# A graph network on one core: scatters and gathers of the last stage alternate tile by tile

## The chip, the cores and the metric

The kernel runs on one core of a Trainium2 chip. A core has five engines with a queue each: TensorE (PE), VectorE (DVE), ScalarE (ACT), GpSimd (POOL) and SyncE (SP). SP issues the plain DMAs; POOL issues the indirect ones, whose row numbers come from a table on the chip. The metric is device time in microseconds (us), the median of several runs. The profile is of one execution, taken by the hardware profiler.

## The reference

Two graph layers over 100000 nodes of 128 features and 25000 edges, each followed by a residual and a layer norm:

```python
x = _layernorm(x + _L0_gnn_ref(x, edge_index, 100000, W), axis=-1)
x = _layernorm(x + _L1_gnn_ref(x, edge_attr_128, edge_weight, src, dst, W1, b1, W2, b2, W3, b3), axis=-1)
```

The first layer is a softmax over the edges that share a destination. The second, which is the kernel's last stage, is:

```python
bf = jnp.exp(-gamma * (dist[:, None] - muk) ** 2)
bf = _ssp(bf @ W1 + b1)
bf = _ssp(bf @ W2 + b2)
cut = _smooth_cutoff(dist)[:, None]
msg = h[src] * edge_feat * bf * cut
node_h = jax.ops.segment_prod(msg, dst, num_segments=N)
return _ssp(node_h @ W3 + b3)
```

`h[src]` is a gather of node rows. Only rows that are some edge's destination change by the product; these are written again at the end, by a scatter.

## The kernel before, in words

The host pads the edges, sorted by destination, to 196 tiles of 128 edges. Four tiles are a quad (`QUAD`), so there are 49 quads (`NQ`).

The first stages (to about 589 us) normalise all 100000 rows, write them to `out`, and compute the first layer's rows, `node_rows` in DRAM. The last stage works on the edges, quad by quad, as a pipeline that each engine runs in its own order (`step_b` of each engine). In its step `i`, VectorE:

- takes statistics of the rows gathered for quad `i` (`row_stats`, L1002 and L1003), with parts of the running product of quad `i-2` in between (L980, L985, L987; the scan L991 a little later);
- computes the hidden layer of quad `i-1` (`hidden`, L1013) and, at L1048, the last small factor of the output rows of quad `i-4`. L1048 comes once per step and serves as the mark of a round below;
- finishes the rows of quad `i-3` (`finish_rows`, L928, L933, L939), normalises half of the gathered rows of quad `i` (L962), multiplies by the edge attributes (`modulate`, L972) and makes the filters of quad `i-1` (`filters`, L1019).

ScalarE's L1221 writes the finished rows of quad `i-4` into the buffer `o[s]`, one of two, and counts up `row_ready`. Before it writes, it waits until all scatters that read this buffer two quads ago have landed (`scattered[s]`). The logarithms of both hidden layers (L1159, L1163, L1165) stand around L1221 on ScalarE, in a fixed order.

POOL runs one unrolled loop. It starts with the gathers of quads 0 to 2 (`LEAD = 3`). Then, in its step `i`, it scatters the rows of quad `k = i-5` from `o[s]` to `out`, and gathers the rows of quad `i+3` into `G`. Each tile is an indirect DMA of its own (128 rows of 512 bytes): `gather` (L463, counts up `row_in`) and the scatter (L506, counts up `scattered[s]`). Ahead of four scatters stand the waits for `row_ready` and for the scatters of two quads ago; ahead of four gathers the wait for the gathers of two quads ago (`wait_past`). No scheduler is involved: each engine's order is the order in which the code is written.

Of the kernel before, what the change touches and what calls it, by code (L numbers as in the profile page):

```python
# [6 lines left out]
QUAD = 4  # L7
# [16 lines left out]
def wait_past(eng, sem, value):  # L24

    if not isinstance(value, int) or value > 0:
        eng.wait_ge(sem, value)
# [68 lines left out]
def gnn_kernel(nc, x, src_tiles, dst_tiles, next_tiles, weight_tiles, src_flat, dst_flat, weight_flat, attr,  # L96
# [7 lines left out]
    NQ = NT // QUAD  # L104
# [7 lines left out]
    node_rows = nc.dram_tensor("node_rows", [NT * P, F], F32).ap()  # L112
# [4 lines left out]
    with ctx:  # L117
        def sb(name, shape, dt=F32):
            return ctx.enter_context(nc.sbuf_tensor(name, shape, dt))
# [4 lines left out]
        def sem2(name):  # L124
            return [sem(name + "_0"), sem(name + "_1")]


        G = sb("gathered", [P, NT, F])
# [4 lines left out]
        row_idx = sb("row_idx", [P, NT], I32)  # L133
# [149 lines left out]
        row_in, scattered = sem2("row_in"), sem2("scattered")  # L283
# [172 lines left out]
        @block.gpsimd  # L456
        def _(pool):
            last_node = nc.gpsimd.snap(nc.gpsimd.to_reg(N - 1))
            last_row = nc.gpsimd.snap(nc.gpsimd.to_reg(NT * P - 1))
            pool.wait_ge(idx_in, 16)  # L460

            def gather(dst, table, idx, t, bound, s):
                nc.gpsimd.indirect_dma_start(dst, None, table, bass.IndirectOffsetOnAxis(ap=idx[:, t:t + 1], axis=0),  # L463
                                             bounds_check=bound, oob_is_err=False).then_inc(s, 16)

            def gather_sources(q):
                wait_past(pool, g_in[q % 2], 64 * (q // 2))
                for t in range(QUAD * q, QUAD * q + QUAD):
                    gather(G[:, t, :], x, src_i, t, last_node, g_in[q % 2])

            for q in range(NQ):
                gather_sources(q)

            def gather_nodes(q):
                if q == XD_SETUP:
                    pool.wait_ge(find_setup, 1)
                if q == XD_FIND:
                    pool.wait_ge(found, 2 * NQ)
                wait_past(pool, u_ready, q - XD + 1)
                wait_past(pool, xd_in[q % XD], 64 * (q // XD))  # L480
                for j in range(QUAD):
                    gather(xd[q % XD][:, j, :], x, out_idx, QUAD * q + j, last_node, xd_in[q % XD])

            pool.wait_ge(idx_ready, 1)
            for q in range(NQ):
                gather_nodes(q)
            pool.wait_ge(rows_found, 1)
            pool.wait_ge(a_stored, 1)

            def gather_rows(q):  # L490
                wait_past(pool, row_in[q % 2], 64 * (q // 2))
                for t in range(QUAD * q, QUAD * q + QUAD):
                    gather(G[:, t, :], node_rows, row_idx, t, last_row, row_in[q % 2])

            LEAD = 3
            for q in range(LEAD):
                gather_rows(q)
            for i in range(NQ + 5):
                k = i - 5
                if k >= 0:  # L500
                    s = k % 2
                    pool.wait_ge(row_ready, k + 1)
                    wait_past(pool, scattered[s], 64 * (k // 2))
                    for j in range(QUAD):
                        t = QUAD * k + j
                        nc.gpsimd.indirect_dma_start(  # L506
                            out, bass.IndirectOffsetOnAxis(ap=out_idx[:, t:t + 1], axis=0), o[s][:, j, :], None,
                            bounds_check=last_node, oob_is_err=False).then_inc(scattered[s], 16)
                if i + LEAD < NQ:
                    gather_rows(i + LEAD)  # L510
            for s in range(2):
                pool.wait_ge(scattered[s], 64 * ((NQ + 1 - s) // 2))

# [897 lines left out]
```

## Time and profile before

| | us |
|---|---|
| median of 3 runs | 1149.96 |
| lowest, highest | 1149.63, 1150.77 |
| the profiled execution | 1149.28 |
| its span, first to last instruction | 1147.50 |
| last stage begins on POOL | 588.94 |
| first scatter | 638.15 |
| last scatter | 1138.37 |

The span is 1.78 us shorter than the time of the same execution. A row of a timeline gives the start, the length, engine, line and operation, what is written from what, and, in brackets, the time for which the engine was idle before it and what ended that. On VectorE and ScalarE the lengths of neighbours overlap by some 0.06 to 0.1 us, so distances between starts tell how long a round takes. On POOL a row is the time in which an indirect DMA is prepared and issued, not that in which its data moves.

### The profile page before, as it was taken

The page shows a single profiled execution, that of the slowest core. Times are in us where ns is not written, and L with a number is a line of the kernel's source. Part 1 is how long each engine was busy: PE and PEld are TensorE (multiplying, and loading weights), DVE is VectorE, ACT ScalarE, POOL GpSimd, SP SyncE. Part 2 cuts the span into 40 slices and gives each one's busy share as a digit, 9 for nine tenths or more (in the row PEclk, how much of TensorE's full clock was granted, in tenths as well). Part 3 has the DMA queues.
Part 4 walks back from the last instruction along what each step waited for, and adds up shares of the span by engine and source line. Part 5 has one row for each costly group of instructions (what it writes and reads, how often), then busy time and mean ns, then how long its engine had stood idle before and what let it go on. Part 6 is the DMA issues. An engine that isn't in the chain of part 4 may idle for free.

```text
span 1147.5 us, 21377 instructions
## 1 busy us (share of the span) xinstructions
PE 688.6 (60%) x2844; PEld 364.3 (32%) x2913; DVE 1072.6 (93%) x4731; ACT 974.2 (85%) x3781; POOL 805.9 (70%) x788
## 2 busy tenths in 40 slices
PE   0577777777467777777826555555555555555550
PEld 0333333333233333333313332332332332233230
DVE  8999999999889999999938999999999999999993
ACT  1599999999579999999947998998998899899882
POOL 6777767777747777777037677777777777777644
PEclk9999999999789999999966668668767767866875
DMA  6588888888479999999853443443544444354320
GB/s 175 161 272 285 285 270 271 291 279 256 146 240 345 335 342 342 337 344 342 284 163 101 118 116 104 131 127 114 126 138 117 122 138 127 113 136 133 118 78 29
DMA packets 160924, 228.08 MB, mean 199 GB/s; under 512 B 22496, under 2 KB 103104, under 8 KB 160854
## 3 DMA queue, kind: packets, MB, share of 16 engines
q1 hardware_dynamic: 135766, 191.14, 50.8%
q0 software_dynamic: 25088, 36.32, 12.5%
q14 instruction: 64, 0.52, 0.2%
q8 instruction: 6, 0.10, 0.0%
HBM read 165.39 MB, written 77.09 MB: 211 GB/s over the span
## 4 chain that ended last, share of the span: by engine, by line
POOL 30%; DVE 23%; ACT 21%; issue 20%; PE 3%; DMA 1%; SPq 1%; ACTq 1%; DVEq 0%; POOLq 0%; another core or an unknown queue 0%
POOL out_dram L506 17%; POOL gathered L463 13%; ACT work L1119 9%; ACT ajunk L1095 8%; DVE work L541 6%; DVE junk L733 4%; DVE junk L745 2%; DVE work L723 2%; PE bank L1250 1%; ACT work L1086 1%; ACT work L1085 1%; ACT work L1102 1%; DVE work L844 0%; DVE tile L737 0%; DVE work L681 0%
## 5 line engine op out<-in xcount | busy, mean ns | idle before, releaser
L1250 PE MATMUL bank<-work,ident 128*128 128x512 f32 x392 | 219.3, 642 | 105.2 <-ACT work L1119 90.6
L463 POOL DMA_INDIRECT gathered<-node_rows,row_idx x196 | 206.0, 1051 | 104.2 <-issue 60.7
L506 POOL DMA_INDIRECT out_dram<-work,out_idx x196 | 197.8, 1009 | 85.9 <-issue 57.3
L463 POOL DMA_INDIRECT gathered<-in_x,src_i x196 | 204.4, 1043 | 68.0 <-issue 60.9
L463 POOL DMA_INDIRECT work<-in_x,out_idx x196 | 197.4, 1007 | 75.1 <-issue 53.7
L1352 PE MATMUL bank<-work,w2s 128*128 128x512 f32 x98 | 100.7, 1131 | 212.0 <-DVE work L1013 212.0
L1119 ACT ACTIVATE work<-bank,work 128x128 f32<-128x128 f32 x784 | 221.1, 417 | 2.3 <-DVE work L688 0.4
L1095 ACT ACTIVATE ajunk<-bank 128x128 f32<-128x128 f32 x784 | 204.0, 290 | 21.4 <-ACT work L1086 12.0
L1095 ACT ACTIVATION_READ_ACCUMULATOR ajunk<-bank 128x1 f32 x784 | 173.6, 221 | 0.0
L541 DVE BATCH_NORM_STATS2 work<-work 128x6 f32<-128x128 f32 x784 | 172.1, 279 | 0.1
L1250 PEld LDWEIGHTS bank<-work,ident 128*128 128x128 f32 x392 | 63.5, 192 | 168.4 <-ACT work L1119 95.1
L1165 ACT ACTIVATE work<-work,ones 128x512 f32<-128x512 f32 x147 | 105.8, 720 | 1.7
L1356 PE MATMUL bank<-work,w1s 128*128 128x512 f32 x98 | 91.1, 1034 | 17.8 <-ACT work L1214 17.8
L1352 PEld LDWEIGHTS bank<-work,w2s 128*128 128x128 f32 x98 | 23.8, 302 | 225.1 <-DVE work L1013 126.5
L1163 ACT ACTIVATE work<-work 128x512 f32<-128x512 f32 x147 | 91.6, 623 | 1.7
L1363 PEld LDWEIGHTS bank<-w3s,work 128*128 128x128 f32 x392 | 73.7, 262 | 34.2 <-issue 30.7
L1221 ACT ACTIVATE work<-work 128x128 f32<-128x128 f32 x196 | 80.0, 479 | 1.8 <-DVE work L1048 1.8
L1363 PE MATMUL bank<-w3s,work 128*128 128x128 f32 x392 | 69.1, 336 | 8.3 <-DVE work L991 4.6
L1002 DVE BATCH_NORM_STATS2 work<-gathered 128x6 f32<-128x128 f32 x196 | 54.8, 279 | 13.7 <-DMA gathered<-node_rows,row_idx 13.7
L733 DVE SCALAR_TENSOR_TENSOR junk<-bank,src_code,iota 128x128 f32<-128x128 f32 x196 | 63.4, 343 | 0.0
L991 DVE TENSOR_TENSOR_SCAN work<-work 128x512 f32<-128x512 f32 x49 | 62.5, 1275 | 0.0
L844 DVE TENSOR_TENSOR_SCAN work<-work,bank 128x512 f32<-128x512 f32 x49 | 62.0, 1266 | 0.0
(206 smaller groups left out, 1802.2 us busy)
## 6 DMA issues: line engine op xcount, KB each, us to landing
work<-in_x SPq DMA_DIRECT2D x98, 512.0 KB
out_dram<-work SPq DMA_DIRECT2D x97, 512.0 KB
work<-decay_flat SPq DMA_DIRECT2D x49, 256.0 KB
node_rows<-work SPq DMA_DIRECT2D x49, 256.0 KB, 4.7
work<-in_weight_flat SPq DMA_DIRECT2D x49, 256.0 KB, 4.3
work<-cont_flat SPq DMA_DIRECT2D x49, 256.0 KB, 3.8
work<-in_attr SPq DMA_DIRECT2D x48, 256.0 KB, 2.9
gathered<-node_rows SPq DMA_DIRECT2D x47, 256.0 KB, 3.0
```

What stands on the lines that cost most here:

```text
L463: nc.gpsimd.indirect_dma_start(dst, None, table, bass.IndirectOffsetOnAxis(ap=idx[:, t:t + 1], axis=0), bounds_check=bound, oob_is_err=Fal ...
L506: nc.gpsimd.indirect_dma_start(out, bass.IndirectOffsetOnAxis(ap=out_idx[:, t:t + 1], axis=0), o[s][:, j, :], None, bounds_check=last_node ...
L541: ins = v.bn_stats(st[i // 2 % 2][:, i % 2 * OCT + j, :], xo[i % 4][:, j, :])
L733: cf.add(v.scalar_tensor_tensor(junk[:, j % 2, :], codes, src_code[:, bass.ds(QUAD * q + j, 1)], iota[:, :], ALU.is_equal, ALU.mult, accum ...
L1095: qs_c.add(a(ajunk[:, j % 2, :], D[s][j // QUAD][:, (j % QUAD) * P:(j % QUAD + 1) * P], ACT.Square, accum_out=qsum[s][:, j:j + 1]))
L1119: ins = a(oo[s][:, j, :], D[s][b][:, (j % QUAD) * P:(j % QUAD + 1) * P], ACT.Copy, scale=scale[s][:, j:j + 1])
L1163: chain.add(a(l, l, ACT.Exp, scale=-1.0))
L1165: chain.add(a(l, l, ACT.Ln, bias=one))
L1250: mm(D[s][b][:, :], ident[:, :], xo[k][:, QUAD * b:QUAD * (b + 1), :], start=True, stop=False)
L1352: mm(Z2[qs][:, :], w2[:, :], h1, start=True, stop=True).then_inc(z2_done, 1)
L1356: mm(Z1[s][:, :], w1[:, :], e0, start=True, stop=True).then_inc(z1_done, 1)
L1363: ins = mm(Z3[qs][:, j * P:(j + 1) * P], prod[qs][:, j * P:(j + 1) * P], w3[:, :], start=False, stop=(j == QUAD - 1))
```

## The change

The four gathers of a step are no longer issued after its four scatters: tile `j` is scattered, then tile `j` of the other quad gathered. The wait ahead of the gathers stands ahead of the first of them, after the first scatter. The gathers before the first scatter and the scatters of the last eight quads keep their order.

```diff
@@ -487,27 +487,29 @@
             pool.wait_ge(rows_found, 1)
             pool.wait_ge(a_stored, 1)
 
-            def gather_rows(q):
-                wait_past(pool, row_in[q % 2], 64 * (q // 2))
-                for t in range(QUAD * q, QUAD * q + QUAD):
-                    gather(G[:, t, :], node_rows, row_idx, t, last_row, row_in[q % 2])
+            def gather_rows(q, j):
+                if j == 0:
+                    wait_past(pool, row_in[q % 2], 64 * (q // 2))
+                t = QUAD * q + j
+                gather(G[:, t, :], node_rows, row_idx, t, last_row, row_in[q % 2])
 
             LEAD = 3
-            for q in range(LEAD):
-                gather_rows(q)
+            for t in range(QUAD * LEAD):
+                gather_rows(t // QUAD, t % QUAD)
             for i in range(NQ + 5):
                 k = i - 5
                 if k >= 0:
                     s = k % 2
                     pool.wait_ge(row_ready, k + 1)
                     wait_past(pool, scattered[s], 64 * (k // 2))
-                    for j in range(QUAD):
+                for j in range(QUAD):
+                    if k >= 0:
                         t = QUAD * k + j
                         nc.gpsimd.indirect_dma_start(
                             out, bass.IndirectOffsetOnAxis(ap=out_idx[:, t:t + 1], axis=0), o[s][:, j, :], None,
                             bounds_check=last_node, oob_is_err=False).then_inc(scattered[s], 16)
-                if i + LEAD < NQ:
-                    gather_rows(i + LEAD)
+                    if i + LEAD < NQ:
+                        gather_rows(i + LEAD, j)
             for s in range(2):
                 pool.wait_ge(scattered[s], 64 * ((NQ + 1 - s) // 2))
 
```

The scatter is L506 before and L508 after. Of POOL's queue this is the step of quad 0, before (scatters are `out_dram<-work`, gathers `gathered<-node_rows`; `x3` are three alike, the bracket names the semaphores waited for ahead of the row):

```order
L463 DMA gathered<-node_rows,row_idx 128x128 x3
L506 DMA out_dram<-work,out_idx 100000x128 [waits row_ready]
L506 DMA out_dram<-work,out_idx 100000x128 x3
L463 DMA gathered<-node_rows,row_idx 128x128 [waits row_in_0]
L463 DMA gathered<-node_rows,row_idx 128x128 x3
L506 DMA out_dram<-work,out_idx 100000x128 [waits row_ready]
```

and like this after, up to the first scatter of quad 1:

```order
L463 DMA gathered<-node_rows,row_idx 128x128 x3
L508 DMA out_dram<-work,out_idx 100000x128 [waits row_ready]
L463 DMA gathered<-node_rows,row_idx 128x128 [waits row_in_0]
L508 DMA out_dram<-work,out_idx 100000x128
L463 DMA gathered<-node_rows,row_idx 128x128
L508 DMA out_dram<-work,out_idx 100000x128
L463 DMA gathered<-node_rows,row_idx 128x128
L508 DMA out_dram<-work,out_idx 100000x128
L463 DMA gathered<-node_rows,row_idx 128x128
L508 DMA out_dram<-work,out_idx 100000x128 [waits row_ready]
```

Of the scatters of quad 0 the first keeps its place, the fourth becomes the seventh DMA of its step; of the gathers the first becomes the second and the last keeps its place. Where the gathers end, at quads 40 and 41, the queue is before:

```order
L506 DMA out_dram<-work,out_idx 100000x128 [waits scattered_0,row_ready]
L506 DMA out_dram<-work,out_idx 100000x128 x3
L463 DMA gathered<-node_rows,row_idx 128x128 [waits row_in_0]
L463 DMA gathered<-node_rows,row_idx 128x128 x3
L506 DMA out_dram<-work,out_idx 100000x128 [waits scattered_1,row_ready]
L506 DMA out_dram<-work,out_idx 100000x128 x3
```

and after:

```order
L508 DMA out_dram<-work,out_idx 100000x128 [waits scattered_0,row_ready]
L463 DMA gathered<-node_rows,row_idx 128x128 [waits row_in_0]
L508 DMA out_dram<-work,out_idx 100000x128
L463 DMA gathered<-node_rows,row_idx 128x128
L508 DMA out_dram<-work,out_idx 100000x128
L463 DMA gathered<-node_rows,row_idx 128x128
L508 DMA out_dram<-work,out_idx 100000x128
L463 DMA gathered<-node_rows,row_idx 128x128
L508 DMA out_dram<-work,out_idx 100000x128 [waits scattered_1,row_ready]
L508 DMA out_dram<-work,out_idx 100000x128 x3
```

Here the last step with gathers, that of quad 40, alternates too, and from the next quad on both versions have scatters alone. The instructions of VectorE, ScalarE, TensorE and SP keep their order.

## Rows read from the trace of the kernel before

**Rows 1.** The page, part 1: busy us, share of the span, instructions.

```profile
PE 688.6 (60%) x2844; PEld 364.3 (32%) x2913; DVE 1072.6 (93%) x4731; ACT 974.2 (85%) x3781; POOL 805.9 (70%) x788
```

**Rows 2.** Busy time by stretch, last stage; then TensorE clock, DMA share, GB/s.

```profile
800.00:850.00 50.00, 25.90 (x75) 15.04 (x76) 49.86 (x172) 45.41 (x102) 38.72 (x38) 0.73 0.48 131
```

**Rows 3.** Timeline of POOL, one steady round (quad 16): start, length, what, idle before.

```profile
809.19 1.01 POOL L506 DMA_INDIRECT out_dram<-work,out_idx  x1 [0.30 <-issue]
810.51 1.04 POOL L506 DMA_INDIRECT out_dram<-work,out_idx  x1 [0.31 <-issue]
811.85 0.97 POOL L506 DMA_INDIRECT out_dram<-work,out_idx  x1 [0.30 <-issue]
813.12 0.97 POOL L506 DMA_INDIRECT out_dram<-work,out_idx  x1 [0.30 <-issue]
814.39 1.05 POOL L463 DMA_INDIRECT gathered<-node_rows,row_idx  x1 [0.30 <-issue]
815.74 1.15 POOL L463 DMA_INDIRECT gathered<-node_rows,row_idx  x1 [0.30 <-issue]
817.20 1.00 POOL L463 DMA_INDIRECT gathered<-node_rows,row_idx  x1 [0.30 <-issue]
818.50 1.00 POOL L463 DMA_INDIRECT gathered<-node_rows,row_idx  x1 [0.31 <-issue]
```

**Rows 4.** Timeline of VectorE over the same round, the rows named.

```profile
806.05 0.15 DVE L1048 SCALAR_TENSOR_TENSOR work<-work 128x4 f32<-128x4 f32 x1
...
810.34 0.60 DVE L962 TENSOR_SCALAR work<-gathered,work 128x128 f32<-128x128 f32 x2
...
810.93 0.69 DVE L972 TENSOR_TENSOR work<-work 128x512 f32<-128x512 f32 x1
...
814.39 0.21 DVE L915 TENSOR_TENSOR work<-work 128x8 f32<-128x8 f32 x1
...
815.32 0.69 DVE L987 TENSOR_TENSOR work<-work 128x512 f32<-128x512 f32 x1
...
816.66 0.16 DVE L1048 SCALAR_TENSOR_TENSOR work<-work 128x4 f32<-128x4 f32 x1
```

**Rows 5.** Timeline of POOL, gathers ahead of the first scatters, and first round.

```profile
626.51 1.56 POOL L463 DMA_INDIRECT gathered<-node_rows,row_idx  x1 [0.30 <-issue]
...
638.15 1.07 POOL L506 DMA_INDIRECT out_dram<-work,out_idx  x1 [4.88 <-ACT work L1221]
...
643.87 1.04 POOL L463 DMA_INDIRECT gathered<-node_rows,row_idx  x1 [0.30 <-issue]
```

**Rows 6.** Timeline of POOL, last rounds, scatters alone.

```profile
1105.47 1.03 POOL L506 DMA_INDIRECT out_dram<-work,out_idx  x1 [5.15 <-ACT work L1221]
...
1108.09 1.53 POOL L506 DMA_INDIRECT out_dram<-work,out_idx  x1 [0.30 <-issue]
...
1138.37 0.97 POOL L506 DMA_INDIRECT out_dram<-work,out_idx  x1 [0.30 <-issue]
```

**Rows 7.** Timeline of VectorE, first round and last rounds, the rows named.

```profile
635.89 0.15 DVE L1048 SCALAR_TENSOR_TENSOR work<-work 128x4 f32<-128x4 f32 x1
...
1092.63 0.15 DVE L1048 SCALAR_TENSOR_TENSOR work<-work 128x4 f32<-128x4 f32 x1
...
1100.98 0.16 DVE L915 TENSOR_TENSOR work<-work 128x8 f32<-128x8 f32 x1
...
1103.21 0.15 DVE L1048 SCALAR_TENSOR_TENSOR work<-work 128x4 f32<-128x4 f32 x1
...
1108.08 0.68 DVE L972 TENSOR_TENSOR work<-work 128x512 f32<-128x512 f32 x1
```

**Rows 8.** Timeline of ScalarE in the steady round.

```profile
806.34 1.63 ACT L1221 ACTIVATE work<-work 128x128 f32<-128x128 f32 x4
808.38 0.69 ACT L1159 ACTIVATE work<-bank,b2c 128x512 f32<-128x512 f32 x1 [0.41 <-PE bank L1352]
...
811.05 0.69 ACT L1159 ACTIVATE work<-bank,b1c 128x512 f32<-128x512 f32 x1 [0.57 <-DVE work L922]
```

**Rows 9.** Chain that ended last, in order of time: start, us, what.

```profile
1126.78 2.55 DMA out_dram<-work,out_idx
```


## The prediction, made before the changed kernel ran

> **What bounds the kernel now.** I read first the busy times of the page: VectorE works 93% of the span, ScalarE 85%, POOL 70% [rows 1]. That average mixes stages, so next the busy time by stretch. The change touches only the last stage (from about 589 us), and in a stretch of it VectorE is busy 49.86 us of 50, ScalarE 45.41, POOL 38.72 [rows 2]. POOL's share looks like room. The timeline of POOL shows that it is not: every one of its DMAs starts 0.30 us after the end of the one before, and that gap is in each row, "issue" [rows 3]. So in the steady part of this stage two engines have no idle time that I can see, VectorE and POOL. The question is which leads.
>
> The length of a round (four tiles, a "quad") answers it. VectorE's L1048 comes once a round: 806.05 and 816.66, 10.61 us apart [rows 4]. In the last rounds, where POOL has no gathers and waits up to 5.15 us for ScalarE [rows 6], the same two marks are 1092.63 and 1103.21, 10.58 us [rows 7]. So VectorE's own work makes the round and POOL costs it about 0.04 us: L915 takes 0.21 us where a gather starts on it, 0.16 where none does [rows 4, 7]. The stage has 41 rounds with four scatters and four gathers (quads 0 to 40), then 8 with scatters alone.
>
> POOL needs almost the same time. Its eight DMAs are the sum of three things.
> - Bare DMAs. A scatter among scatters takes 0.97 [rows 6], a gather among gathers 1.00 [rows 3], both with the 0.30 gap: 4 x 1.275 + 4 x 1.30 = 10.30 us.
> - The first DMA of another kind. The first gather after scatters takes 1.04 to 1.05, not 1.00 [rows 3, 5]. The first scatter after gathers takes 1.01, not 0.97 [rows 3]. That it is the change of kind shows where nothing else differs: 638.15 follows gathers, 1105.47 follows scatters, both start 2.26 us after L1048, and they take 1.07 and 1.03 [rows 5 to 7]. So 0.04 for a scatter, 0.045 for a gather, two changes a round: 0.085.
> - Waits on VectorE. The scatter at 1108.09 starts 0.01 us behind L972 and takes 1.53 [rows 6, 7]: 0.56 more, L972's length less its tail. In the steady round the second gather (815.74) starts inside L987 (815.32) and takes 1.15: 0.15 of waiting. The second scatter (810.51) starts inside L962 (810.34): 0.07 [rows 3, 4].
>
> 10.30 + 0.085 + 0.15 + 0.07 = 10.61, the measured round. That equality is no accident: left alone POOL would be a little quicker than VectorE, creeps forward until the second gather runs into L987, and is released with its end, each round. POOL hangs on VectorE by a wait of 0.15 us, and this 0.15 is all the room there is.
>
> **The change, part by part.** No instruction is added, removed or made larger. After it the eight DMAs of a round stand scatter, gather, scatter, gather.
>
> *Changes of kind.* Two become eight: six more, three of each, 3 x 0.04 + 3 x 0.045 = +0.255 us a round for POOL. Its bare round becomes 10.30 + 0.34 = 10.64 before any wait. The trace never shows a strict alternation, so the price has two bounds: nothing, if a kind stays at hand when it was used one DMA ago, and 0.045 each from the rows. I take the rows' value, because a scatter pays it after four gathers whether or not it waits.
>
> *Who leads.* 10.64 is above 10.58 to 10.61. The hook at L987 no longer holds: POOL would slip behind 0.03 to 0.06 us a round even with no wait, and as it slips, its eight starts move across L962, L972, L985, L987 and the scan L991. One such start costs up to 0.56 [rows 5, 6]. Moving the eight starts (1.33 us apart) through the round over those instructions gives waits of 0.1 to 1.5 us a round, about 0.65 in the mean. POOL then falls back some 0.7 us per round.
>
> *What is late next.* Three queues stand behind it. (a) Gathers run three quads ahead: the quad fetched behind quad 16's scatters is read three rounds after the next L1002, some 23 us after it has landed. No cost. (b) The wait for rows at the head of a round is passed already, 1.22 us late now (806.34 + 1.63 = 807.97 against 809.19 [rows 3, 8]). (c) ScalarE's L1221 waits until the four scatters that read this buffer two rounds ago have landed. The last of them was the fourth DMA of the round and becomes the seventh, where 817.20 stands now. With 2.5 us to land [rows 9] it is done at 819.7, and L1221 of quad 18 starts at 806.34 + 2 x 10.61 = 827.6 [rows 8]. That leaves 7.9 us (11.7 before). ScalarE has 0.6 to 1.0 us of idle in the round to give [rows 8]. So POOL may fall 8.5 to 9 us behind for nothing. Behind L1221 on ScalarE stand the terms for the filters and the hidden layer, and VectorE waits for those.
>
> *The sum.* At 0.7 us a round the 9 us are gone after about 13 rounds. The other 28 rounds go at POOL's pace. There its first scatter starts about 1.4 us into VectorE's next round, and stepping the eight starts on from there meets the end of L991, the start of L962 and little else: 0.2 to 0.6 us of waits, a round of 10.8 to 11.2. I take 11.0, 0.4 above 10.61: 28 x 0.4 = 11.2 us. The bounds: 0.03 x 28 = 1 us if no start met a wait, and (0.03 + 0.85) x 30 = 26 us if it met the mean of scattered starts. At the end nothing comes back and nothing is added: the last eight quads have no gathers, four scatters take POOL 5 to 6 us against a round of 10.58, and 10 us of arrears are gone in two or three rounds. Span 1147.5 + 11.2 = 1158.7. The profiled run's time was 1149.28 with that span, so 1.8 us lie around it, and the median is another 0.7 above: **1161 us**.
>
> **A rule beside the rows.** The trace has the scatter at 1108.09 held for 0.56 us by L972, a tensor_tensor with both inputs in SBUF [rows 6, 7]. The Trainium skill, page "SBUF — State Buffer", section "Who interferes with whom", has such an instruction take only the read interface that it shares with GpSimd, and infers that descriptor generation, which needs the write interface, isn't held by it. By that rule POOL would slip only the 0.03 to 0.06 a round, and the row is against it. The section also says that whoever issues first gets the pair for its whole instruction. Here L962 starts at 810.34 and L972 at 810.93, while the scatter from 810.51 to 811.55 runs [rows 3, 4], so a DMA of POOL doesn't hold VectorE for its length.
>
> **Rivals.**
> 1. *The hook holds (not slower).* If alternating kinds cost nothing, POOL's bare round is 10.30 and it still ends up waiting on L987. With up to about 0.03 each it holds too (10.30 + 0.24 = 10.54). The decisive point is some 0.035 us per change. For it: the price is seen only after a run of the other kind. Against: it is the same 0.04 in every round. The round stays 10.58 to 10.64, since a start moved by 0.05 us may hit L915 or miss it: 41 x (-0.04 to +0.03) = -1.7 to +1.2 us, **1148.3 to 1151.2**.
> 2. *The slip stays small.* POOL is the slower one, but the starts find a gap, or push a short instruction of VectorE (as at L915, 0.05) and thus keep step at 10.64 to 10.67. Below 0.2 us a round, 41 rounds use up 8 us and ScalarE never waits. Or VectorE is carried along: 41 x 0.03 to 0.06. **1150 to 1152.5**.
> 3. *Tensor_tensor doesn't hold POOL*, the rule above. Slip 0.03 to 0.06, 41 rounds, at most 2.5 us, inside the 9: **1150**. The 1.53 speaks against it.
>
> **How the numbers follow.** Forecast (POOL leads, 1152.5 to 1176): 0.57. Rival 1: 0.27. Rival 2: 0.11. Rival 3: 0.03. Something that I don't see, either way: 0.02. Less than 0.2% (2.3 us) can't be told from no change here. Faster by more needs over 0.055 us off each of 41 rounds, and only 0.04 can come back from L915: 0.04. Within 0.2% are rivals 1 and 3 and most of 2, 0.38. Slower 0.58. The likeliest alone spans 1152.5 to 1176; the range reaches over the rivals too and leaves out little below 1148.5 and above 1175.
>
> **What would show it.** In steady rounds of the changed kernel: each scatter at least 1.01 and each gather at least 1.04 (rival 1: 0.97 and 1.00). POOL's first scatter of a round falls further behind the end of L1221, from 1.2 to about 10 us, then stays there. From about quad 13 ScalarE idles before L1221 for a landing of out_dram, and VectorE, busy 49.8 of 50 now, drops to about 48. Rounds of 11.0 us there, 10.6 before. It would be wrong if the lag stayed below 2 us, if ScalarE never waited for a scatter, or if the idle time of VectorE came from gathers.

## The result and the profile after

| | before | after |
|---|---|---|
| median, us (20 runs each) | 1149.66 | 1154.85 |
| lowest, highest | 1148.06, 1150.77 | 1149.30, 1160.02 |
| the profiled execution, its span | 1149.28, 1147.5 | 1154.71, 1152.9 |

The ratio is 1.0045, with a 95% interval of 1.003 to 1.006: the change costs 5.2 us. The prediction's 1161 us is 11.3 us above this median. The spread is a result too: 2.7 us from lowest to highest before, 10.7 us after, and seven of the twenty runs after lie between 1157.3 and 1160.1.

Lines that stand behind the edit are two higher now: L508 is the scatter, L987 and L989 are the former L985 and L987, L993 the scan, L1050 the mark of a round, L1223 the output rows, L917 and L918 the former L915 and L916.

The page of the kernel after, part 1, answers to [rows 1], and its row of L1223 shows what is new (busy us, mean ns | idle time before it, and what ended most of that):

```profile
PE 691.1 (60%) x2844; PEld 366.6 (32%) x2913; DVE 1072.3 (93%) x4731; ACT 974.2 (85%) x3781; POOL 820.2 (71%) x788
...
L1223 ACT ACTIVATE work<-work 128x128 f32<-128x128 f32 x196 | 80.3, 480 | 22.8 <-DMA out_dram<-work,out_idx 20.5
```

VectorE and ScalarE do what they did. POOL is busy 14.3 us longer with the same 788 instructions. ScalarE stands idle for 20.5 us until scatters have landed. By stretch, as in [rows 2], with a later stretch beside it:

```profile
800.00:850.00 50.00, 25.44 (x73) 14.43 (x75) 49.86 (x170) 45.85 (x102) 38.39 (x39) 0.76 0.49 131
1000.00:1050.00 50.00, 27.10 (x81) 15.52 (x82) 47.49 (x172) 43.24 (x96) 39.01 (x36) 0.72 0.39 112
```

VectorE is full to 850 us, as before. After 1000 us it works 47.5 of 50. So the loss is not spread over the stage.

**How far POOL is behind.** ScalarE's L1223 ends, and POOL's first scatter of that quad starts so much later: this is the lag. Timeline of ScalarE, L1223 for quads 16, 22, 30 and 31 (four tiles in one row):

```profile
805.83 1.64 ACT L1223 ACTIVATE work<-work 128x128 f32<-128x128 f32 x4
...
869.63 1.63 ACT L1223 ACTIVATE work<-work 128x128 f32<-128x128 f32 x4
...
955.61 1.65 ACT L1223 ACTIVATE work<-work 128x128 f32<-128x128 f32 x4 [1.01 <-DMA out_dram<-work,out_idx]
...
968.22 1.65 ACT L1223 ACTIVATE work<-work 128x128 f32<-128x128 f32 x4 [3.00 <-DMA out_dram<-work,out_idx]
```

Timeline of POOL, the first scatters of the same quads:

```profile
812.69 1.01 POOL L508 DMA_INDIRECT out_dram<-work,out_idx  x1 [0.31 <-issue]
...
877.71 1.01 POOL L508 DMA_INDIRECT out_dram<-work,out_idx  x1 [0.31 <-issue]
...
966.70 1.00 POOL L508 DMA_INDIRECT out_dram<-work,out_idx  x1 [0.31 <-issue]
...
977.54 1.00 POOL L508 DMA_INDIRECT out_dram<-work,out_idx  x1 [0.31 <-issue]
```

The lags are 812.69 - 807.47 = 5.22, 877.71 - 871.26 = 6.45, 966.70 - 957.26 = 9.44 and 977.54 - 969.87 = 7.67 us. Read so for every quad, the lag is 0.28 at quad 0, 1.2, 2.5 at quad 2, 2.6 to quad 7, 3.8 at quad 8, 5.2 from quad 11 to 21, 6.4 at quad 22, 9.4 at quad 30, and never as much as 10. To quad 22 it climbs in steps of 1.2 to 1.3 us, with rests between. From quad 23 on ScalarE waits before L1223 for a landing, 18 times in all. The wait of 3.00 us at 968.22 is carried to VectorE: two marks, the second one quad later, and between them its wait for ScalarE, in the timeline of VectorE:

```profile
964.84 0.15 DVE L1050 SCALAR_TENSOR_TENSOR work<-work 128x4 f32<-128x4 f32 x1
...
971.89 0.75 DVE L1021 SCALAR_TENSOR_TENSOR work<-bank,nb,work 128x512 f32<-128x512 f32 x1 [1.49 <-ACT work L1167]
...
976.99 0.15 DVE L1050 SCALAR_TENSOR_TENSOR work<-work 128x4 f32<-128x4 f32 x1
```

That round is 12.15 us. There are five such (quads 31, 34, 37, 39, 41: 12.15, 12.35, 11.30, 11.39, 11.35). Over the 10.62 of a round of the kernel before they hold 1.53 + 1.73 + 0.68 + 0.77 + 0.73 = 5.4 us. The other 35 rounds from quad 2 to 41 take 10.63 in the mean, as those of the kernel before do. From the mark of quad 2 to that of quad 42 it is 430.54 us, 424.98 before: 5.6 us more, and the last scatter starts at 1143.77, 1138.37 before [rows 6]. This is the loss.

What VectorE waits for on the way is in its waits between 660 and 1080 us (us in total, times, longest):

```profile
DVE work L1021 <- ACT work L1167: 4.6, 4, 1.7
```

L1167 is the last step of a hidden layer's logarithm, queued behind L1223 on ScalarE. No wait for a gather is among them.

**A round in which POOL rests.** Quad 15, timeline of POOL:

```profile
794.05 1.08 POOL L508 DMA_INDIRECT out_dram<-work,out_idx  x1 [0.31 <-issue]
...
800.72 1.02 POOL L463 DMA_INDIRECT gathered<-node_rows,row_idx  x1 [0.30 <-issue]
802.05 1.00 POOL L508 DMA_INDIRECT out_dram<-work,out_idx  x1 [0.31 <-issue]
803.36 1.02 POOL L463 DMA_INDIRECT gathered<-node_rows,row_idx  x1 [0.30 <-issue]
804.69 1.09 POOL L508 DMA_INDIRECT out_dram<-work,out_idx  x1 [0.31 <-issue]
```

and VectorE in the same round, from its mark on:

```profile
794.91 0.15 DVE L1050 SCALAR_TENSOR_TENSOR work<-work 128x4 f32<-128x4 f32 x1
...
803.33 0.25 DVE L918 TENSOR_TENSOR work<-work 128x16 f32<-128x16 f32 x1
803.49 0.68 DVE L987 TENSOR_TENSOR work<-work 128x512 f32<-128x512 f32 x1
804.09 0.15 DVE L921 TENSOR_TENSOR work<-work 128x8 f32<-128x8 f32 x1
804.20 0.69 DVE L989 TENSOR_TENSOR work<-work 128x512 f32<-128x512 f32 x1
```

The gather at 803.36 starts 0.03 us after L918, passes, and stretches L918 to 0.25. L987 starts 0.16 us after L918. The next scatter waits 0.08 us for the end of L989. From 794.05 to 804.69 POOL's round is 10.64 us. VectorE, pushed by 0.07 us, has 10.64 as well.

**A round in which it loses.** Quad 21, POOL:

```profile
865.93 1.00 POOL L508 DMA_INDIRECT out_dram<-work,out_idx  x1 [0.30 <-issue]
867.24 1.66 POOL L463 DMA_INDIRECT gathered<-node_rows,row_idx  x1 [0.30 <-issue]
869.20 1.00 POOL L508 DMA_INDIRECT out_dram<-work,out_idx  x1 [0.31 <-issue]
870.51 1.61 POOL L463 DMA_INDIRECT gathered<-node_rows,row_idx  x1 [0.30 <-issue]
```

and VectorE:

```profile
858.78 0.15 DVE L1050 SCALAR_TENSOR_TENSOR work<-work 128x4 f32<-128x4 f32 x1
...
867.20 0.18 DVE L918 TENSOR_TENSOR work<-work 128x16 f32<-128x16 f32 x1
867.28 0.68 DVE L987 TENSOR_TENSOR work<-work 128x512 f32<-128x512 f32 x1
...
869.35 0.15 DVE L1050 SCALAR_TENSOR_TENSOR work<-work 128x4 f32<-128x4 f32 x1
870.02 1.27 DVE L993 TENSOR_TENSOR_SCAN work<-work 128x512 f32<-128x512 f32 x1
```

Here the gather starts 0.04 us after L918. L918 keeps its 0.18, L987 follows after 0.08, and the gather waits for all of it: 1.66, which is 0.64 more. The next gather meets the scan and waits 0.59 more. POOL has lost 1.23 us, the step of the lag, and from here on this is called a slip; VectorE's round is 10.57.

So the same gather, in the same place, wins or loses. In the round of VectorE (counted from its mark) it starts at 803.36 - 794.91 = 8.45 us in the one case and at 867.24 - 858.78 = 8.46 in the other. The mark itself doesn't decide: in the trace's nanoseconds, gathers in that position pass at 8.447 to 8.473 us and lose at 8.455 to 8.458. Counted from the start of L918 the two part: a gather that starts up to 36 ns after it passes, one that starts 37 to 39 ns after it loses. In the other traces of this order with L918 and L987 as they are here, no start before 34 ns loses and none from 39 ns on passes. Before the change the gather at 814.39 starts 8.34 us after its mark [rows 3, 4], about 0.1 us earlier, and no DMA in the stage's steady rounds takes 1.58 us or more.

**The size of the DMAs.** Scatters take 1.00 and gathers 1.02 when they alternate. Before, the groups had 0.97 and 1.00 with 1.01 and 1.04 to 1.05 for the first of each [rows 3]. Alternation therefore costs about 0.03 per change of kind, not 0.04 and 0.045. A scatter and a gather that meet no wait take 2.64 us together, so POOL's bare round is 4 x 2.64 = 10.56.

**The end.** Timeline of POOL where the gathers stop:

```profile
1088.16 1.60 POOL L508 DMA_INDIRECT out_dram<-work,out_idx  x1 [0.31 <-issue]
1090.07 0.98 POOL L508 DMA_INDIRECT out_dram<-work,out_idx  x1 [0.30 <-issue]
...
1099.77 1.11 POOL L508 DMA_INDIRECT out_dram<-work,out_idx  x1 [0.72 <-ACT work L1223]
...
1110.42 1.03 POOL L508 DMA_INDIRECT out_dram<-work,out_idx  x1 [5.16 <-ACT work L1223]
```

Rounds of four scatters take 5.7 and 5.9 us, and at 1099.77 POOL waits for ScalarE again. Nothing of the loss comes back.

### The profile page after: what moved, and what is told of

It reads as the page before. It is cut to its first block, busy times and chain, and to the rows that moved or that the text cites. A ratio compares the mean times of both kernels' runs of the same rounds, so it can differ in the third digit from the quotient of the medians.

```text
span 1152.9 us, 21377 instructions
## 1 busy us (share of the span) xinstructions
PE 691.1 (60%) x2844; PEld 366.6 (32%) x2913; DVE 1072.3 (93%) x4731; ACT 974.2 (85%) x3781; POOL 820.2 (71%) x788
## 4 chain that ended last, share of the span: by engine, by line
POOL 30%; DVE 27%; ACT 19%; issue 18%; PE 2%; DMA 2%; SPq 1%; ACTq 0%; DVEq 0%; POOLq 0%; another core or an unknown queue 0%
POOL out_dram L508 16%; POOL gathered L463 14%; ACT work L1121 8%; DVE work L543 7%; ACT ajunk L1097 7%; DVE junk L735 4%; DVE junk L747 3%; DVE work L725 2%; DMA out_dram<-work,out_idx 1%; PE bank L1252 1%; ACT work L1088 1%; ACT work L1087 1%; DVE work L846 1%; DVE tile L739 1%; DVE work L683 1%
## 5 line engine op out<-in xcount | busy, mean ns | idle before, releaser
L508 POOL DMA_INDIRECT out_dram<-work,out_idx x196 | 210.8, 1075 | 77.8 <-issue 56.6
L1167 ACT ACTIVATE work<-work,ones 128x512 f32<-128x512 f32 x147 | 105.8, 719 | 1.7
L1223 ACT ACTIVATE work<-work 128x128 f32<-128x128 f32 x196 | 80.3, 480 | 22.8 <-DMA out_dram<-work,out_idx 20.5
L1365 PE MATMUL bank<-w3s,work 128*128 128x128 f32 x392 | 71.7, 344 | 8.2 <-DVE work L993 4.6
L1004 DVE BATCH_NORM_STATS2 work<-gathered 128x6 f32<-128x128 f32 x196 | 54.2, 277 | 13.6 <-DMA gathered<-node_rows,row_idx 13.6
L993 DVE TENSOR_TENSOR_SCAN work<-work 128x512 f32<-128x512 f32 x49 | 62.4, 1274 | 0.0
```

The costliest lines, as they stand in the source:

```text
L508: nc.gpsimd.indirect_dma_start(out, bass.IndirectOffsetOnAxis(ap=out_idx[:, t:t + 1], axis=0), o[s][:, j, :], None, bounds_check=last_node ...
L1167: chain.add(a(l, l, ACT.Ln, bias=one))
L1365: ins = mm(Z3[qs][:, j * P:(j + 1) * P], prod[qs][:, j * P:(j + 1) * P], w3[:, :], start=False, stop=(j == QUAD - 1))
```

## Experiments

The theory: alternation makes POOL's round as long as VectorE's, POOL is held by large instructions of VectorE and falls behind, and this costs time only because L1223 waits for landed scatters from a buffer of two. Rivals: the later place of the fourth scatter is the cause by itself; VectorE carries the cost through short instructions; the price of a change of kind alone makes the loss. Ratios are to the kernel before, on the same chip, with 95% intervals.

### Four output buffers, with the change and without

With the changed order, ScalarE may write four quads ahead of the landed scatters, not two:

```diff
-        o = take2(QUAD, F)
+        o = [take(QUAD, F) for _ in range(4)]
...
-                    wait_past(act, scattered[s4], 64 * h4)
+                    wait_past(act, scattered[k4], 64 * (r4 - 1))
```

(four `scattered` semaphores, and POOL and ScalarE count modulo 4). The same with the old order is the control.

> The changed order (scatter, gather, ...) with four output buffers in place of two, so that ScalarE waits for scatters of four quads ago. My theory: POOL slips against VectorE by jumps of about 1.2 us, and time is lost only because the lag (up to 10 us) reaches ScalarE's wait for the buffer. With four buffers the room is about 29 us, so POOL may slip as before (lag 10 us or more in late rounds, durations 1.00 and 1.02 with some of 1.6) but VectorE's rounds stay 10.57 to 10.65 throughout, ScalarE waits for no landing, and the time is that of the kernel before, 1149 to 1151 us, with a spread of under 2 us. Rival A, VectorE is slowed directly by POOL's DMAs on the shared port: the time stays at about 1155. Rival B, the wait for gathered rows: stays at about 1155.

> Control: the order of before (four scatters, four gathers) with four output buffers. Lag stays 1.2 us, so the buffers are worth nothing: 1149 to 1150.5 us, the same as before. If it is faster, the buffers help by themselves and the run with the changed order has to be compared with this one.

Measured, with the change: 1147.58 (1146.15 to 1147.90), ratio 0.9979 [0.997, 0.9988]. POOL falls back further than ever: 34 DMAs of 1.58 us or more, a lag of 23.9 us at the last gather. But the page has

```profile
L1224 ACT ACTIVATE work<-work 128x128 f32<-128x128 f32 x196 | 80.0, 479 | 2.3 <-DVE work L1050 2.2
```

and VectorE's rounds stay at 10.57 to 10.65 (but for quad 5, 10.92 here and before). Its mark of quad 41 is at 1070.43, in the control at 1070.41. The lag costs nothing until ScalarE waits for it.

1147.58 is less than the 1149 to 1151 that was expected, and the control says why.

The control: 1146.06 (1144.84 to 1147.60), 0.997 [0.9958, 0.9982]. No gain was expected of it, and it has 3.5 us; its rounds and lag are those of before. The gain lies behind the last scatter: from its start to the end of the span it is 1137.76 to 1143.6 = 5.8 us, against 1138.37 to 1147.5 = 9.1 us before. What differs there is POOL's own last drain, after all data have landed: 3.3 us long against 6.6. With the changed order and four buffers it is 5.8 too (1139.27 to 1145.1). So against its own control the changed order is 1.5 us slower by the medians, though the intervals overlap, and its last scatter starts 1.5 us later in the trace: the last scatters of POOL, which was 24 us behind, don't quite catch up.

### Pairs, and gathers first

Two scatters, two gathers, twice a round (four changes of kind, not eight), and, in the second kernel, all four gathers ahead of the four scatters but behind the same wait (two changes, every scatter later):

```diff
+                for kind, j in (('S', 0), ('S', 1), ('G', 0), ('G', 1), ('S', 2), ('S', 3), ('G', 2), ('G', 3)):
```

```diff
+                for kind, j in (('G', 0), ('G', 1), ('G', 2), ('G', 3), ('S', 0), ('S', 1), ('S', 2), ('S', 3)):
```

> POOL goes two scatters, two gathers, two scatters, two gathers: four changes of kind a round in place of two or eight, the last scatter as the sixth DMA. My theory (each change costs POOL some 0.03 us, and slipping begins when the sum of a round brings a start onto the edge of L985): a bare round of 10.38 to 10.45, the hook on VectorE holds, lag stays under 1.5 us, 1149 to 1150.5 us. Rival, every change of kind costs VectorE directly in proportion: a third of the loss, about 1151.5. Rival, lateness of the scatters: two thirds of the loss, 1153.

> Four gathers, then four scatters, behind the same wait for finished rows: two changes of kind as before, but the last scatter is the eighth DMA of the step, later than in the changed kernel. My theory: no more changes than before, so no slip; the room for ScalarE falls to about 6 us and isn't used: 1149 to 1150.5 us, lag of the first gather about 1.2 us. Rival, lateness of the scatters is what costs: at least the 5 us of the changed kernel, 1155 or more.

Measured: pairs 1149.37 (1148.47 to 1150.96), 1.0001 [0.9992, 1.001]; gathers first 1149.44 (1147.97 to 1150.92), 0.9999 [0.9989, 1.0008]. With gathers first the first scatter is 6.4 us behind the end of L1223 in the rounds with gathers, and the last is the eighth DMA of its round, where the changed kernel has the seventh, and nothing is lost: a late place alone is not the cause. Pairs slips twice at the start (four DMAs of 1.6 us), then its lag stays at 3.9 us. The time is as expected; the lag was expected under 1.5, and the bare round at 10.38 to 10.45, where the next run has 10.58. POOL's timeline, in one round of pairs, whose marks on VectorE are at 794.66 and 805.29:

```profile
803.09 1.04 POOL L463 DMA_INDIRECT gathered<-node_rows,row_idx  x1 [0.30 <-issue]
804.44 1.07 POOL L463 DMA_INDIRECT gathered<-node_rows,row_idx  x1 [0.31 <-issue]
805.82 1.01 POOL L508 DMA_INDIRECT out_dram<-work,out_idx  x1 [0.30 <-issue]
807.13 0.99 POOL L508 DMA_INDIRECT out_dram<-work,out_idx  x1 [0.30 <-issue]
```

The gather at 803.09 starts at 8.43 us of the round; in the other rounds at rest it is 8.42 to 8.44, at most 17 ns after the start of L918, well short of the border. The two bare rounds are almost the same, as the next run shows, and one slips to the end, the other not.

### The price of a change of kind by itself

Kernel before, with 56 more indirect DMAs at the end, where all other engines are idle; the scatters go to a scratch tensor:

```diff
+            for kind in "SSSSGGGG" * 3 + "SG" * 8 + "SSGG" * 4:
```

> The order of before, and behind its last wait 56 more DMAs on POOL with all other engines idle: three times four scatters (to a scratch table) and four gathers, then eight times scatter and gather alternating, then four times two and two. The time is longer by some 75 us and isn't compared. Only the durations count: 0.97 and 1.00 inside a group. My theory as predicted: the first of a kind after the other 1.01 and 1.045 in every pattern, so an alternating round of 10.64. From the changed kernel's rows I now expect less in alternation: 1.00 to 1.01 and 1.02 to 1.03, a bare round of 10.54 to 10.56. Rival, the extra time comes from VectorE: none of it here.

The run took 1226.65 us with the added work. Timeline of POOL, four scatters and two gathers, then alternation (L520 is the scatter, L465 the gather):

```profile
1152.22 1.01 POOL L520 DMA_INDIRECT scratch<-gathered,out_idx  x1 [0.30 <-issue]
1153.54 0.99 POOL L520 DMA_INDIRECT scratch<-gathered,out_idx  x1 [0.30 <-issue]
1154.83 0.98 POOL L520 DMA_INDIRECT scratch<-gathered,out_idx  x1 [0.30 <-issue]
1156.12 0.97 POOL L520 DMA_INDIRECT scratch<-gathered,out_idx  x1 [0.30 <-issue]
1157.39 1.05 POOL L465 DMA_INDIRECT gathered<-node_rows,row_idx  x1 [0.30 <-issue]
1158.75 1.01 POOL L465 DMA_INDIRECT gathered<-node_rows,row_idx  x1 [0.31 <-issue]
...
1179.71 1.02 POOL L465 DMA_INDIRECT gathered<-node_rows,row_idx  x1 [0.30 <-issue]
1181.04 1.01 POOL L520 DMA_INDIRECT scratch<-gathered,out_idx  x1 [0.31 <-issue]
```

The price is there with VectorE idle, so it is POOL's own. It fades over two or three DMAs of a group, and in alternation it is about 0.03 for each. From 1179.71 on two DMAs take 2.63 to 2.65 us and eight, a round of alternation, 10.57 to 10.58; pairs take 10.58, groups 10.44 to 10.45. The forecast's 10.64 isn't reached, and the bare rounds of pairs and of alternation don't differ enough to tell why one falls behind.

### A gap of VectorE ahead of L987, with the change and without

If the race between the gather and L987 decides, a tiny instruction between L918 and L987 might let the DMA in. One column of a scratch tile is cleared there, once a round; in the controls the same instruction stands in the old order, or one product later:

```diff
                     dve.wait_ge(cont_in[s], 16 * (h + 1))
+                    v.memset(junk[:, 0, q:q + 1], 0.0)
                     prod_c.add(v.tensor_tensor(d0, m, cont[s], ALU.mult))
```

```diff
                 if n == 2:
+                    v.memset(junk[:, 0, q:q + 1], 0.0)
                     prod_c.add(v.tensor_tensor(d1, m, d0, ALU.subtract))
```

> The changed order, with one tiny VectorE instruction added per quad (a memset of one element, no shared port) between L918 and L987, where POOL's gather starts at 8.45 us of the round and gets in ahead of L987 or, 5 ns later, behind it. My theory: a lost race costs 0.6 us twice because L918 and L987 follow each other without a gap. With the gap POOL gets in after L918 and the slips at this place end: no DMA of 1.6 us in the rounds at rest, lag under 4 us to the end, VectorE rounds of 10.63 to 10.70, and a time of 1150.5 to 1153 (41 to 49 rounds x 0.06 us for the added instruction). Rival, slips are noise of another place: lag climbs to 10 us as before, 1155 to 1158.

> Control: the same added VectorE instruction in the order of before. 49 x 0.06 = 3 us at most, 1150.5 to 1153; less if the push of POOL on L915 (0.05 us a round) goes with it: then 1150 to 1151.

> The changed order with the same tiny VectorE instruction, but behind L987 (ahead of L989) in place of ahead of it. Control for after_gap (1147.9 us, lag 1.3). My theory: what matters is that POOL can get in between L918 and L987, where its DMA starts at 8.45 us of the round; an instruction behind L987 leaves that race as it is, so DMAs of 1.6 us come back, the lag climbs past 6 us in the profile, and the time is 1152 to 1160 with a spread of several us. Rival: any small instruction on VectorE gives POOL the few hundredths of a us that it lacks per round; then 1148 to 1149.5 as with after_gap, and no slips.

Measured, ahead of L987, with the change: 1147.89 (1146.64 to 1149.54), 0.9991 [0.9982, 1.0]. Timelines of POOL and of VectorE around one such start (L988 is the former L987):

```profile
821.46 1.02 POOL L463 DMA_INDIRECT gathered<-node_rows,row_idx  x1 [0.30 <-issue]
822.79 1.00 POOL L508 DMA_INDIRECT out_dram<-work,out_idx  x1 [0.31 <-issue]
```

```profile
822.74 0.18 DVE L918 TENSOR_TENSOR work<-work 128x16 f32<-128x16 f32 x1
822.83 0.69 DVE L988 TENSOR_TENSOR work<-work 128x512 f32<-128x512 f32 x1
822.86 0.06 DVE L987 MEMSET junk<- 128x1 f32 x1
```

The scatter starts 0.05 us after L918, past the border where a DMA lost, and passes at 1.00 without a push of VectorE. No DMA of the stage takes 1.58, the lag stays at 1.27, the round is 10.58. The whole loss is gone with one instruction, and the time is below the 1150.5 to 1153 that was expected. How it does this is not shown: the trace has no real gap, as L988 starts 0.09 us after L918, as before, and the tiny instruction is recorded behind the start of L988.

In the old order the same instruction gives 1150.01 (1148.42 to 1150.75), 1.0009 [1.0, 1.0018]: no gain. Of the two kernels with the instruction the alternating one is the faster, by 2.1 us; its rounds are 10.58, the other's 10.63. One product later, between L987 and L989, with the change: 1154.63 (1154.19 to 1157.04), 1.0059 [1.0046, 1.0073], 24 DMAs of 1.58 or more, a lag over 6.3 from quad 10 to 41, and

```profile
L1224 ACT ACTIVATE work<-work 128x128 f32<-128x128 f32 x196 | 80.4, 480 | 34.8 <-DMA out_dram<-work,out_idx 32.5
```

So it is the place ahead of L987 that counts, not one more instruction on VectorE.

### Both edits

> Both edits on the changed order: the tiny VectorE instruction ahead of L987 and four output buffers. If the two gains are separate things (VectorE rounds of 10.58 in place of 10.63 from the first, a final drain of POOL of 3.3 us in place of 6.6 from the second), it is faster than the kernel before by both: 1144 to 1145.5 us, lag 1.3 us, no DMA over 1.5 us in rounds 2 to 40. If the first gain was only room for the lag, nothing is left of it here: 1146 to 1147.5.

Four buffers and the gap, changed order: 1145.70 (1144.77 to 1147.85), 0.9976 [0.9967, 0.9985]. It slips once, at quad 22 (two DMAs, of 1.34 and 1.63), where none was expected, and the lag stays at 2.6. It beats the kernel before, but not the old order with four buffers, whose interval (0.9958 to 0.9982) overlaps with it. So the alternation is 2.1 us ahead in one comparison and nothing in the other, and never worth its risk here.

### The changed kernel, three more executions

> The changed kernel unchanged, to see how its time goes with its slips. My theory: each DMA start at 8.455 us of the round or later on L987 loses the race and adds 1.2 us of lag, a start 5 ns earlier wins; it is chance how early that happens, so the time (1149 to 1160) follows from when the lag comes to 8 us: if that is before quad 20, 1157 or more, if never, 1149 to 1151. Rival: the time differs with no relation to the slips.

> A second look at the changed kernel, with the same two expectations: time by the quad at which the lag comes to 8 us, or no relation of the two.

> A third look at the changed kernel, with the same two expectations: time by the quad at which the lag comes to 8 us, or no relation of the two.

| | first execution | 1 | 2 | 3 |
|---|---|---|---|---|
| time, us | 1154.71 | 1159.89 | 1160.97 | 1158.80 |
| first quad for which ScalarE waits | 23 | 12 | 12 | 16 |
| its waits for landings, us | 20.5 | 37.9 | 36.9 | 30.6 |
| from the mark of quad 2 to that of quad 42, us (425.0 in the kernel before) | 430.5 | 435.8 | 435.4 | 432.9 |

The page's row for execution 1:

```profile
L1223 ACT ACTIVATE work<-work 128x128 f32<-128x128 f32 x196 | 80.6, 482 | 40.2 <-DMA out_dram<-work,out_idx 37.9
```

One kernel, one mechanism, and a time that depends on how early the slips come, as was expected. In executions 1 and 2 the lag is 8.1 at quad 12, from 0.3 at quad 0: 0.65 us a round. In the first execution it is 9.4 at quad 30: 0.30 a round, with eleven quads of rest at 5.2. Once ScalarE's waits reach VectorE the pace is the same in all: from quad 31 to 42 of the first execution (1087.00 - 964.84) / 11 = 11.1 us a round, from quad 16 to 42 of executions 1 and 2 11.04 and 11.02. What executions 2 and 3 are later by beyond this, 1.4 and 1.8 us, was there before quad 2: their marks of it are at 657.85 and 658.21, that of the first execution at 656.46.

## Why the prediction was wrong in its size

- **Slower, and by which way: right, but in part by luck.** POOL and VectorE were both full, POOL fell behind, ScalarE's L1223 met scatters that had not landed, and VectorE lost time behind ScalarE. Four buffers take this last step away, and the loss goes with it. Rivals 1 and 2 needed a lag that stays small; it doesn't. The luck is in the first step: that POOL falls behind at all was reckoned from a bare round of 10.64, and with the measured one the same reckoning gives rival 1, no loss.
- **Changes of kind: mis-sized.** The prediction took "0.04 for a scatter, 0.045 for a gather" from a first DMA after four of the other kind, and so 10.64 for the bare round. Alternating DMAs pay about 0.03, the round is 10.56 to 10.58, and that is not clearly above VectorE's 10.57. The prediction put its decisive point at 0.035 a change; by it the hook should have held. Its sign of it, scatters of at least 1.01 and gathers of at least 1.04, didn't come: they are 1.00 and 1.02.
- **"The hook at L987 no longer holds": right, for another reason.** It fails on where POOL's starts fall. The hold was one DMA that ran into L987 by 0.15. With other lengths the starts settle 0.1 us later in VectorE's round, on the border some 0.04 us behind the start of L918. Pairs, with the same bare round, rests short of it and loses nothing; with the inserted instruction DMAs pass that start up to 0.07 us behind L918.
- **"POOL then falls back some 0.7 us per round": the step that failed.** It was a mean over starts spread evenly through the round (given as 0.65, and as 0.85 where the upper bound of 26 us is worked out). In fact POOL slips 1.2 us at once, rests for up to eleven rounds, then slips again. In the first execution, whose time is that of the median, the mean is 0.30, so the room was used up at quad 23 and not 13, and the full pace came at quad 31. Two of the three later executions do show 0.65 and a first wait at quad 12, and their times, 1159.9 and 1161.0, are the forecast. The median run isn't one of them: that the slip would differ from run to run, the prediction didn't say.
- **The room of 8.5 to 9 us: nearly right, with a wrong term.** The lag levels off between 7.7 and 10. ScalarE's first short wait comes earlier, at a lag of 6. The prediction took 2.5 us from the start of a scatter to its landing [rows 9], from the last rounds, where no gathers run. With both kinds it isn't one number: by the trace's semaphore counts the fourth scatter of a quad lands 2.2 to 2.3 us after its start while POOL rests (quads 11 to 20), 5.6 at quad 21, and 4.2 at quad 29, where L1223 starts at 968.22, 4.3 us after the scatter's start at 963.90. (Its room before the change, 11.7, is 12.0 by its own count: 827.6 less 813.12 + 2.5 [rows 3].)
- **"A round of 10.8 to 11.2. I take 11.0": right**, 11.0 to 11.1. By the forecast 28 such rounds were 11.2 us. The first execution has 11 of them, quads 31 to 41: 122.2 us against 116.8 in the kernel before, 5.4 us, nearly all of its loss.
- **Gathers without cost, nothing back at the end: right.** In the steady part VectorE's statistics (L1004) don't wait for a gather, and after the last gather the lag is gone within two rounds.
- **Rival 3, tensor_tensor doesn't hold POOL: fell.** The gather at 867.24 takes 1.66 behind L987, a tensor_tensor from SBUF. The Trainium skill, page "SBUF — State Buffer", section "Who interferes with whom", infers that such an instruction leaves descriptor generation alone; here the DMA is held. No run tells whether it is held in writing its descriptors or in reading its row numbers. The other half of the story, that a DMA of POOL pushes VectorE by 0.07 at most and not for its 1.02, held as the rows of before had it.

Open: why the kinds cost anything at all; what moves the starts by some nanoseconds from run to run, and so decides the time; how the inserted instruction lets the DMA pass; why POOL's last drain is 3.3 us shorter with four buffers. The border was not moved by some hundredths in a run, so its place is read from the traces alone.

## What to carry to other kernels

When two engines have rounds of the same length, look at where in the round the one starts against the long instructions of the other, not only at the sum: a few hundredths of a microsecond may decide between a push of 0.07 and a wait of 0.64 plus what the delay then meets. Arrears of an issuing engine are free until a buffer comes back late, so price that depth first (here two buffers to four removed the loss), and take several executions, since a race on a border shows as spread before it shows as a median.

## What was not expected of the hardware

- The time of one kernel varied by 10.7 us, with nearly the same granted clock (0.83 to 0.85), and the traces show no other cause than starts that fall some nanoseconds to one or the other side of a border.
- A DMA of POOL pays for the kind of the ones ahead of it: the first gather after scatters 1.05, the second 1.01, then 1.00; in alternation 1.02 to 1.03; scatters 1.01, 0.99, 0.98, 0.97.
- From the start of the last scatter to the end of the span: 9.1 us with two output buffers and their semaphores (before, after, with the gap), 5.8 us with four, in each kernel. This alone made the four-buffer versions 3.3 us faster.
